# Cross-attention of a decoder layer: two heads weighed in column halves, softmax sums on POOL, new order of work

## The chip, the cores and the metric

The kernel runs on one core of one Trainium2 chip. A core has TensorE (PE: matrix products; its weight loads are listed as PEld), VectorE (DVE), ScalarE (ACT), GpSimd (POOL) and SyncE (SP, which here only issues DMAs). Each engine runs its own instructions in order; they meet at semaphores. The metric is the device time in microseconds of one execution.

## The reference

One decoder layer over `x` of 16 x 224 x 512, with 750 context tokens per batch item: self-attention, cross-attention, then a quantised feed-forward part. The change touches cross-attention alone (`_rms` below is the root-mean-square norm of a head of 64 numbers):

```
x  = x + self_attention(layernorm(x))                 # 16 heads of 32
q  = _rms(layernorm(x) @ wq.T) -> 16 heads x 224 x 64
k  = _rms(ctx @ wk.T)          ->  4 heads x 750 x 64
v  =      ctx @ wv.T           ->  4 heads x 750 x 64
scores = q @ k.T                                      # four q heads share one k, v head
out    = softmax(scores, over the 750 tokens) @ v     # 16 heads x 224 x 64
x  = x + out @ wo.T                                   # 1024 -> 512
x  = x + ffn(layernorm(x))
```

## The kernel before, in words

The program runs stage after stage: self-attention, query projection (it writes `qn` to memory), `cross_attention` (line 952 on), feed-forward. The parts of `cross_attention` are these.

**Batches and slots.** There are 16 batches (`NB`). Each is done in 8 slots (`U`), one for each pair of query heads. A slot holds 2 heads x 224 queries = 448 columns. The 750 context tokens lie in 6 tiles of 125 tokens (`CT`, `CW`), so scores stand with the tokens on the partitions: 125 x 448. Every slot does:

- "m0" to "m3": rough scores (L1250, products of 512 and 238 columns) and their maximum on DVE (L1435), always for the next slot. "x": `spread_max` on PE (L1257) and `shift` on DVE (L1440, L1442) put the negative maxima beside the queries in `q_max`.
- "s0" to "s5": `scores` on PE (L1267 with the high part, L1268 with the low part and the maximum), then `exponent` on ACT (L1343) into one of the `RING` buffers `expo`.
- "w0" to "w5": `weigh_values` on PE (L1279). The stationary operand is 128 columns wide: 64 columns of values and 64 columns of ones, so that one product gives the weighed values in one half of the partitions and the softmax sum, 64 times over, in the other half. The data are plain fp32, for which the trace shows two MATMULs for each call; F32R data show one. The steps w3 to w5 run in the slot after.
- "n0" to "n2": `quotients`. ACT takes Ln and Exp of the sums (L1351, L1352), DVE refines the reciprocal (L1452, L1453) and multiplies (L1455), ACT rounds the high part (L1357), DVE takes the low part (L1460). All of them have 64 partitions x 448 columns.

**Pieces.** The rest is cut into pieces, which `PIECES` spreads over the places p0 to p5 of each slot: "kv" projects keys and values of a context tile of the next batch (12 products of 512 columns, then ACT, then POOL squares the keys and makes the low part of a later context tile, L1501); "km", "kr", "ks" norm the keys on DVE (`scale_keys` L1412: two instructions a piece); "kt" and "qt" turn keys and queries (4 transposes each, then ACT, then DVE); "wo" is the output product of one half of the queries (24 products of 512 columns, then DVE adds the residual). The banks for them are two, taken in turn (`take_bank`): a piece waits until the reader of the piece two before has finished.

**Order.** `walk` goes through `ORDER`, the same list for PE, ACT, DVE and POOL. Each engine picks from it what it has to do, in this order, and nothing is reordered. `steps` unrolls the first and the last batch and loops over the 14 between. `first` does the pieces of batch 0 before any slot, `last` what is left at the end. SP loads by slot (`CTX_LOADS`, `Q_LOADS`).

Self-attention is not changed, but it holds a form that is of use: its `weigh_values` (L486, L489) writes four heads into four groups of 32 columns of the array, each product with its own output partitions.

## Time and profile before

| what | us |
|---|---|
| median of 3 runs (lowest, highest) | 4003.81 (3997.95, 4004.77) |
| the profiled execution's own time | 4006.89 |
| its span in the trace | 4004.9 |
| of it before the first slot of cross-attention | 1257.0 |
| cross-attention, first `spread_max` to last residual | 1257.0 to 3034.9 |
| of it the 14 batches of the loop | 1354.4 to 2923.6 |
| feed-forward after it | 970.0 |

The times of the table below the span are places on the trace's axis, which starts at the first instruction. A PE busy time counts pipelined matmuls with their modelled ends, so two matmuls in a row overlap in it; how much of the engine one takes is read from the distance between starts. The timeline merges neighbours of one line into one row with a count.

### The profile page before, as it was taken

Reading aid. Unit: us, or ns where it says so; the run is one execution under the profiler, and the core shown is the slowest. Engines: PE = TensorE matmul, PEld = TensorE weight load, DVE = VectorE, ACT = ScalarE, POOL = GpSimd, SP = SyncE. Lnnn points to the kernel's source line nnn. Section 1 sums busy time; section 2 is a strip of 40 time slices with the busy share of each in tenths; the row PEclk is TensorE's granted clock in tenths of the full one; section 3 lists DMA queues with packets and bytes.
Section 4 is the critical chain, followed back from the end, with each engine's and each line's share of the span. In section 5 each row is a group of like instructions: output and inputs, shape, how many; then the busy total and the mean of one; then the engine's idle time right before and its main releaser. Section 6 shows DMA issues by size and latency. Waiting matters only on the chain. (4 is left out here: it accounts for less than half of the span.)

```text
span 4004.9 us, 54718 instructions
## 1 busy us (share of the span) xinstructions
PE 3359.7 (84%) x15392; PEld 2435.4 (61%) x15392; DVE 2597.3 (65%) x4511; ACT 1959.2 (49%) x4273; POOL 552.8 (14%) x526
## 2 busy tenths in 40 slices
PE   3777778786967999999999999999992899992399
PEld 2555556564755666666666666666661688771287
DVE  5666666664754666666666666766675665777853
ACT  2544444454543445544444454544443333766763
POOL 1222222231331001101110000101100110000000
PEclk9899999997988999999999999999996899996699
DMA  1000000001332111111111111111104445788874
GB/s 56 24 15 28 28 28 28 14 24 55 121 121 63 34 41 31 41 35 43 35 43 41 38 36 33 41 33 43 37 15 162 148 152 174 256 277 320 295 259 157
DMA packets 289058, 342.87 MB, mean 86 GB/s; under 512 B 137760, under 2 KB 162336, under 8 KB 287776
## 3 DMA queue, kind: packets, MB, share of 16 engines
...
q14 instruction: 77, 0.63, 0.1%
...
## 5 line engine op out<-in xcount | busy, mean ns | idle before, releaser
L1279 PE MATMUL b_pv<-b_expo,b_v 125*128 125x448 f32 x1536 | 697.1, 546 | 0.0
L1435 DVE TENSOR_REDUCE b_neg_max<-b_max 112x1 fp32r<-112x750 f32 x512 | 480.7, 939 | 325.8 <-PE b_max L1250 319.9
L1343 ACT ACTIVATE b_expo<-b_score 125x448 f32<-125x448 f32 x768 | 415.1, 540 | 543.4 <-PE b_score L1268 410.3
L1267 PE MATMUL b_score<-b_qs,b_k_high 128*125 128x448 f32 x768 | 455.2, 593 | 28.1 <-DVE b_q_max L1442 27.8
L1250 PE MATMUL b_max<-b_k_high,b_qs 128*112 128x512 f32 (+1 forms) x1024 | 294.0, 369 | 14.2 <-DVE b_neg_max L1435 14.1
L1279 PEld LDWEIGHTS b_pv<-b_expo,b_v 125*128 125x128 f32 x1536 | 260.0, 192 | 64.1 <-issue 29.0
L1268 PE MATMUL b_score<-b_q_max,b_k_low 68*125 68x448 f32 x768 | 285.2, 371 | 0.0
L67 PE MATMUL d_prod<-f_wd_high,f_d_ot_high 128*128 128x512 f32 x336 | 132.8, 395 | 140.4 <-DVE f_d_ot_low L2334 140.3
L543 ACT ACTIVATE a_prob<-a_prob,a_neg_max 112x112 f32<-112x112 f32 (+1 forms) x512 | 215.3, 424 | 48.3 <-DVE a_inv_total L659 47.3
L1267 PEld LDWEIGHTS b_score<-b_qs,b_k_high 128*125 128x125 f32 x768 | 144.8, 189 | 149.4 <-issue 115.6
L709 POOL TENSOR_TENSOR a_prob<-a_prob,a_inv_total 112x448 f32<-112x448 f32 (+1 forms) x128 | 164.6, 1306 | 478.4 <-DVE a_inv_total L659 478.4
L1250 PEld LDWEIGHTS b_max<-b_k_high,b_qs 128*112 128x112 f32 x1024 | 168.5, 180 | 93.3 <-DVE b_neg_max L1435 47.1
L67 PE MATMUL b_piece<-b_wkv_high,b_cpair_high 128*125 128x512 f32 x384 | 183.9, 479 | 40.8 <-POOL b_cpair_low L1501 38.5
L1268 PEld LDWEIGHTS b_score<-b_q_max,b_k_low 68*125 68x125 f32 x768 | 146.6, 191 | 86.7 <-issue 84.5
L1501 POOL TENSOR_TENSOR b_cpair_low<-b_craw,b_cpair_high 128x500 fp32r<-128x500 f32 x96 | 121.8, 1275 | 547.5 <-ACT b_cpair_high L1307 546.6
L1507 POOL TENSOR_TENSOR b_square<-b_kv 125x256 f32<-125x256 f32 x96 | 60.0, 625 | 989.2 <-ACT b_kv L1314 989.2
L531 ACT ACTIVATE a_qt_high<-a_shared 128x224 fp32r<-128x224 f32 x64 | 22.9, 357 | 339.4 <-PE a_shared L437 339.4
L1918 ACT ACTIVATE f_g_out<-g_prod 128x512 f32<-128x512 f32 x168 | 99.9, 594 | 175.4 <-PE g_prod L69 174.3
L67 PE MATMUL a_shared<-a_wqkv_high,a_xnt_high 128*112 128x512 f32 x384 | 177.1, 461 | 5.5 <-DVE a_kpad_low L631 2.7
L68 PE MATMUL a_shared<-a_wqkv_high,a_xnt_low 128*112 128x512 f32 x384 | 166.1, 432 | 0.0
L69 PE MATMUL a_shared<-a_wqkv_low,a_xnt_high 128*112 128x512 f32 x384 | 164.3, 428 | 0.0
L1314 ACT ACTIVATE b_kv<-b_piece 125x512 f32<-125x512 f32 x96 | 57.4, 597 | 215.4 <-PE b_piece L69 215.4
...
## 6 DMA issues: line engine op xcount, KB each, us to landing
b_q<-qn SPq DMA_DIRECT2D x512, 56.0 KB, 2.0
...
```

The lines of the kernel that those rows point to most:

```text
L67: pe.matmul(out, sh, mh, start=start, stop=False)
L68: pe.matmul(out, sl, mh, start=False, stop=False)
L69: return pe.matmul(out, sh, ml, start=False, stop=stop)
L543: act.activation(prob[g][:, h, c], prob[g][:, h, c], ACT.Exp, bias=neg_max[:, q, h:h + 1], scale=SCALE, accum_out=total[:, q, h:h + 1]).th ...
L709: pool.tensor_tensor(pr[:, :, c0:c1], pr[:, :, c0:c1], inv_total[:, q, :, None].broadcast_to([TQ, GH, c1 - c0]), ALU.mult).then_inc(prob_d ...
L1250: m = pe.matmul(max_bank[0:TQ, c0:c1], qs[:, h, q * TQ:(q + 1) * TQ], k_high[:, j, c0:c1], start=True, stop=True)
L1267: pe.matmul(bank, k_high[:, j, cols], qs[:, 2 * u:2 * u + 2, :].rearrange("p h t -> p (h t)"), start=True, stop=False)
L1268: pe.matmul(bank, k_low[:, j, cols], q_max[u % 2][:, :, :].rearrange("p h t -> p (h t)"), start=False, stop=True).then_inc(score_done, 1)
L1279: pe.matmul(pv_bank[u % 2][:, 0:2 * SEQ], v[:, t, j // 2, pair_, :].rearrange("p a d -> p (a d)"), expo[place(u, t)][:, :], start=t == 0, ...
L1343: act.activation(expo[place(u, t)][:, :], score_bank[t % 2][0:CW, 0:2 * SEQ], ACT.Exp).then_inc(exp_done, 1)
L1435: dve.tensor_reduce(neg_max[:, s:s + 1], max_bank[0:TQ, 0:CTX], AX.X, ALU.max, negate=True).then_inc(max_done, 1)
L1501: pool.tensor_tensor(cpair[n % 2][1][:, :, :], craw[n % 2][:, :, :], bits(cpair[n % 2][0][:, :, :]), ALU.subtract).then_inc(c_low, 1)
```

## The change

- `weigh_values`: the stationary operand is the 64 columns of values alone. Each step is two products of 224 columns, one for each head, into the lower and the upper half of the output partitions. There are no columns of ones any more; `v` holds one copy of the values.
- The softmax sums: POOL adds the six `expo` tiles of a slot into `summed` ("a1" to "a5", five additions of 125 x 448). A new PE step "z0" (`add_up`) multiplies `summed` by 64 columns of ones, again as two products of 224 columns in two halves. The ring grows from 4 to 8 buffers, and `exponent` also waits until POOL has read the buffer.
- The quotients are then 128 partitions x 224 columns instead of 64 x 448. The high part and the low part ("l0") are taken two slots after the scores.
- `ORDER` is new: the steps w3, w4, w5 stand together, and w0, w1, w2. DVE has a list of its own, `DVE_ORDER`.
- The output product is cut in four steps of 12 products: the half of `wo` that needs slots 0 to 3 in slots 5 and 7 of the same batch, the other half in slots 1 and 2 of the next batch; DVE adds four times instead of twice. The rows of `wo` are laid out to fit.
- `PIECES` and the loads are spread anew. `key_root` is cut in two, with its refinement in the first `scale_keys`; turning keys waits for its own third of the scaled keys alone. The split of the values ("sv") is a piece on ACT.

```diff
...
-        RING = 4
+        RING = 8
...
+        v = sb("v", [CW, CT, KVH, XD])
+        ones = sb("ones", [CW, XD])
         q2 = [sb(f"q2_{i}", [TQ, NQ, 2, 2, XD]) for i in range(4)]
...
-        excess = sb("excess", [P, 2 * SEQ])
-        attn = sb("attn", [P, 2 * SEQ])
+        summed = [sb(f"summed{i}", [CW, 2 * SEQ]) for i in range(2)]
+        recip = sb("recip", [P, SEQ])
+        excess = sb("excess", [P, SEQ])
+        attn = sb("attn", [P, SEQ])
...
-        PIECES = [[("kt", 3), ("kt", 4), None, None, ("kt", 5), ("wo", 0)],
-                  [("wo", 1), None, None, None, None, ("kv", 0)],
-                  [("km", 0), ("qt", 6), ("kv", 1), None, ("km", 1), ("kv", 2)],
-                  [("km", 2), ("qt", 7), None, None, ("kv", 3), None],
-                  [("km", 3), None, ("qt", 0), ("kv", 4), ("km", 4), ("kv", 5)],
-                  [("km", 5), ("kr", 0), ("ks", 0), ("ks", 1), ("ks", 2), ("qt", 1)],
-                  [("kt", 0), ("kt", 1), None, ("kt", 2), None, ("qt", 2)],
-                  [("qt", 3), ("qt", 4), None, ("qt", 5), None, None]]
-
-
+        PIECES = [[("kt", 3), ("kt", 4), ("kt", 5), ("sv", 1), ("kv", 0), None],
+                  [("qt", 6), ("wo", 0), ("km", 0), ("kv", 1), None, None],
+                  [("qt", 7), ("wo", 1), ("km", 1), ("kv", 2), None, None],
+                  [("km", 2), ("kv", 3), ("qt", 0), ("kv", 4), ("km", 3), None],
+                  [("kv", 5), ("km", 4), ("km", 5), ("kr", 0), ("qt", 1), ("kr", 1)],
+                  [("ks", 0), ("ks", 1), ("wo", 2), ("ks", 2), ("qt", 2), None],
+                  [("kt", 0), ("kt", 1), ("kt", 2), ("sv", 0), ("qt", 3), None],
+                  [("qt", 4), ("wo", 3), None, ("qt", 5), None, None]]
         def next_batch(kind, n):
-            return kind in ("kv", "km", "kr", "ks") or (kind == "kt" and n < 3) or (kind == "qt" and n < 6)
-
-
-        CTX_LOADS = {0: (0, 1, 2, 3), 3: (4, 5)}
-        Q_LOADS = {0: ((0, 6),), 1: ((0, 7),), 2: ((1, 0),), 3: ((1, 1),), 4: ((1, 2), (1, 3)), 6: ((1, 4), (1, 5))}
-
-
-
-
-        ORDER = ("m0 s0 p0 w3 s1 m1 p1 w4 s2 m2 w5 n0 p2 "
-                 "s3 m3 n1 w0 p3 s4 x s5 w1 n2 p4 w2 p5").split()
+            return kind in ("kv", "km", "kr", "ks") or (kind == "kt" and n < 3) or (kind == "qt" and n < 6) or (kind == "sv" and n == 0)
+
+
+        CTX_LOADS = {0: (0, 1, 2, 3), 2: (4,), 3: (5,)}
+        Q_LOADS = {0: ((0, 7), (1, 0)), 1: ((1, 1),), 2: ((1, 2),), 3: ((1, 3),), 4: ((1, 4), (1, 5)), 5: ((1, 6),)}
+
+
+        ORDER = ("m0 a5 s0 l0 p0 s1 m1 w3 w4 w5 a1 p1 m2 s2 p2 s3 a2 z0 m3 n0 s4 a3 p3 s5 a4 x "
+                 "p4 w0 w1 w2 p5").split()
+        DVE_ORDER = "m0 l0 m1 p0 m2 p1 m3 p2 x n0 p3 p4 p5".split()
...
+        def walk(b, u, front, back, do, order=ORDER):
             last_unit = (b, u - 1) if u else (b - 1, U - 1)
             next_unit = (b, u + 1) if u < U - 1 else (b + 1, 0)
-            for o in ORDER:
+            for o in order:
...
                         continue
-                    if kind == "wo":
...
                         do[kind](*next_unit, n)
-                elif kind == "n" or (kind == "w" and n >= CT - 3):
+                elif kind == "l":
+                    if u > 1 or back:
+                        do[kind](*((b, u - 2) if u > 1 else (b - 1, u + U - 2)), n)
...
+        def output_step(n):
+
+            return (1, n, 2 + n) if n < 2 else (0, n - 2, n - 2)
...
+                pe.wait_ge(k_scaled, at(b, 3, c + 1))
                 bank = take_bank(("kt", n), kt_low, at(b, 6, n + 1))
...
-            def output(b, q):
-                pe.wait_ge(attn_low, at(b, U, U))
-                bank = take_bank(("wo", q), wo_read, at(b, 2, q + 1))
-                for k in range(NWO):
+            def output(b, n):
+                half, q, i = output_step(n)
+                pe.wait_ge(attn_low, at(b, U, 4 * half + 4))
+                bank = take_bank(("wo", n), wo_read, at(b, 4, i + 1))
+                for k in range(4 * half, 4 * half + 4):
                     m = split_matmul(pe, bank[0:TQ, 0:D], [t[:, k, q * TQ:(q + 1) * TQ] for t in attnt],
-                                     [t[:, k, :] for t in wo], k == 0, k == NWO - 1)
+                                     [t[:, k, :] for t in wo], k % 4 == 0, k % 4 == 3)
                 m.then_inc(wo_done, 1)
...
-                pair_ = slice(0, 2) if j % 2 == 0 else slice(1, 3)
-                pe.matmul(pv_bank[u % 2][:, 0:2 * SEQ], v[:, t, j // 2, pair_, :].rearrange("p a d -> p (a d)"),
-                          expo[place(u, t)][:, :], start=t == 0, stop=t == CT - 1).then_inc(ring_used, 1)
-
-            do = {"s": scores, "m": rough_scores, "x": spread_max, "w": weigh_values,
+                for h in range(2):
+                    m = pe.matmul(pv_bank[u % 2][h * XD:(h + 1) * XD, 0:SEQ], v[:, t, j, :],
+                                  expo[place(u, t)][:, h * SEQ:(h + 1) * SEQ], start=t == 0, stop=t == CT - 1)
+                m.then_inc(ring_used, 1)
+
+            def add_up(b, u, _):
+
+                pe.wait_ge(summed_done, summed_to(b, u, CT - 1))
+                for h in range(2):
+                    m = pe.matmul(pv_bank[u % 2][h * XD:(h + 1) * XD, SEQ:2 * SEQ], ones[:, :],
+                                  summed[u % 2][:, h * SEQ:(h + 1) * SEQ], start=True, stop=True)
+                m.then_inc(total_done, 1)
+
+            do = {"s": scores, "m": rough_scores, "x": spread_max, "w": weigh_values, "z": add_up,
                   "wo": output, "kv": project, "kt": turn_k, "qt": turn_q}
...
+                    act.wait_ge(ring_used, at(b, 48, i - RING + 1))
+                    act.wait_ge(summed_done, summed_to(b, (i - RING) // CT, (i - RING) % CT))
                 act.activation(expo[place(u, t)][:, :], score_bank[t % 2][0:CW, 0:2 * SEQ], ACT.Exp).then_inc(exp_done, 1)
...
-            def quotients(b, u, part):
-                j = u // 2
-                out, sums = rows(j)
-                if part == 0:
-                    act.wait_ge(ring_used, at(b, 48, 6 * u + 6))
-                    wait(act, attn_done, at(b, U, u))
-                    own.done(act.activation(recip[sums, :], pv_bank[u % 2][sums, 0:2 * SEQ], ACT.Ln))
-                    act.activation(recip[sums, :], recip[sums, :], ACT.Exp, scale=-1.0).then_inc(recip_done, 1)
-                if part == 2:
-                    act.wait_ge(attn_done, at(b, U, u + 1))
-                    wait(act, wo_done, at(b - 1, 2, 2))
-                    k = (j // 2) * XG + 2 * (u % 2)
-                    act.activation(attnt[0][out, k:k + 2, :], attn[out, :].rearrange("p (h t) -> p h t", h=2),
-                                   ACT.Copy).then_inc(attn_high, 1)
+            def reciprocals(b, u, _):
+                act.wait_ge(total_done, at(b, U, u + 1))
+                wait(act, attn_done, at(b, U, u))
+                own.done(act.activation(recip[:, :], pv_bank[u % 2][:, SEQ:2 * SEQ], ACT.Ln))
+                act.activation(recip[:, :], recip[:, :], ACT.Exp, scale=-1.0).then_inc(recip_done, 1)
+
+            def high_attn(b, u, _):
+                act.wait_ge(attn_done, at(b, U, u + 1))
+                wait(act, wo_done, at(b - 1, 4, 2 * (u // 4) + 2))
+                act.activation(attnt[0][:, u, :], attn[:, :], ACT.Copy).then_inc(attn_high, 1)
...
+            def key_root(b, part):
+                if part == 0:
+                    dve.wait_ge(mean_done, at(b, CT, CT))
+                    dve.tensor_scalar(mean_sq[:, :], mean_sq[:, :], 1.0 / XD, RMS_EPS, ALU.mult, ALU.add).then_inc(var_done, 1)
...
+                if n == 0:
+                    dve.wait_ge(var_done, at(b, 1, 1))
+                    dve.wait_ge(root_done, at(b, 1, 1))
+                    refine_root(dve, own, k_root[:, :], mean_sq[:, :], newton[:, :])
                 wait(dve, kt_done, at(b - 1, 6, 6))
                 for t in (2 * n, 2 * n + 1):
...
-            def quotients(b, u, part):
-                j = u // 2
-                out, sums = rows(j)
-                bank = pv_bank[u % 2]
-                if part == 1:
-                    dve.wait_ge(recip_done, at(b, U, u + 1))
-                    own.done(dve.tensor_tensor(excess[sums, :], bank[sums, 0:2 * SEQ], recip[sums, :], ALU.mult))
-                    own.done(dve.scalar_tensor_tensor(excess[out, :], excess[sums, :], -2.0, recip[sums, :], ALU.add, ALU.mult))
-                    wait(dve, attn_low, at(b, U, u))
-                    dve.scalar_tensor_tensor(attn[out, :], excess[out, :], -1.0, bank[out, 0:2 * SEQ], ALU.mult,
-                                             ALU.mult).then_inc(attn_done, 1)
-                if part == 2:
-                    dve.wait_ge(attn_high, at(b, U, u + 1))
-                    k = (j // 2) * XG + 2 * (u % 2)
-                    dve.tensor_tensor(attnt[1][out, k:k + 2, :], attn[out, :].rearrange("p (h t) -> p h t", h=2),
-                                      bits(attnt[0][out, k:k + 2, :]), ALU.subtract).then_inc(attn_low, 1)
-
...
+            def quotients(b, u, _):
+                dve.wait_ge(recip_done, at(b, U, u + 1))
+                own.done(dve.tensor_tensor(excess[:, :], pv_bank[u % 2][:, SEQ:2 * SEQ], recip[:, :], ALU.mult))
+                own.done(dve.scalar_tensor_tensor(excess[:, :], excess[:, :], -2.0, recip[:, :], ALU.add, ALU.mult))
+                wait(dve, attn_low, at(b, U, u))
+                dve.scalar_tensor_tensor(attn[:, :], excess[:, :], -1.0, pv_bank[u % 2][:, 0:SEQ], ALU.mult,
+                                         ALU.mult).then_inc(attn_done, 1)
+
+            def low_attn(b, u, _):
+                dve.wait_ge(attn_high, at(b, U, u + 1))
+                dve.tensor_tensor(attnt[1][:, u, :], attn[:, :], bits(attnt[0][:, u, :]), ALU.subtract).then_inc(attn_low, 1)
+
...
+                bank = piece_bank[BANK[("wo", n)]]
+                dve.wait_ge(wo_done, at(b, 4, i + 1))
+                if half == 0 and q == 0:
                     dve.wait_ge(res_in, at(b, 16, 16))
                     wait(dve, x2_out, at(b, 16, 0))
-                dve.tensor_tensor(xout[:, q, :], piece_bank[BANK[("wo", q)]][0:TQ, 0:D], xres[:, q, :], ALU.add).then_inc(wo_read, 1)
-
-            do = {"m": maximum, "x": shift, "n": quotients, "wo": residual, "km": mean_squares,
+                if half == 1:
+                    dve.wait_ge(wo_read, at(b, 4, q + 1))
+                before = xres if half == 0 else xout
+                dve.tensor_tensor(xout[:, q, :], bank[0:TQ, 0:D], before[:, q, :], ALU.add).then_inc(wo_read, 1)
+
+            do = {"m": maximum, "x": shift, "n": quotients, "l": low_attn, "wo": residual, "km": mean_squares,
                   "kr": key_root, "ks": scale_keys, "kt": low_k, "qt": low_q}
...
-                walk(b, u, front, back, do)
+                walk(b, u, front, back, do, DVE_ORDER)
...
+            def add_exponentials(b, u, t):
+
+                pool.wait_ge(exp_done, at(b, 48, 6 * u + t + 1))
+                if t == 1:
+                    wait(pool, total_done, at(b, U, u - 1))
+                    first_, second = expo[place(u, 0)], expo[place(u, 1)]
+                else:
+                    pool.wait_ge(summed_done, summed_to(b, u, t - 1))
+                    first_, second = summed[u % 2], expo[place(u, t)]
+                pool.tensor_tensor(summed[u % 2][:, :], first_[:, :], second[:, :], ALU.add).then_inc(summed_done, 1)
+
+            do = {"kv": squares, "a": add_exponentials}
...
-        "cross_wo_t": a["L0_xattn_wo"].T.reshape(2, 2, XG, XD, D).transpose(1, 3, 0, 2, 4).reshape(P, 2 * XG, D),
+        "cross_wo_t": a["L0_xattn_wo"].T.reshape(2 * XG, P, D).transpose(1, 0, 2),
         "q_norm_w": a["L0_xattn_q_norm_w"], "k_norm_w": a["L0_xattn_k_norm_w"],
...
```

## Rows read from the trace of the kernel before

**Rows 1.** Page of the kernel before: busy time of each engine, share of the span.

```profile
PE 3359.7 (84%) x15392; PEld 2435.4 (61%) x15392; DVE 2597.3 (65%) x4511; ACT 1959.2 (49%) x4273; POOL 552.8 (14%) x526
```

**Rows 2.** Windows view, the fourteen middle batches: length, busy us per engine, clock, DMA.

```profile
1354.40:2923.60 1569.20, 1505.92 (x6161) 1011.21 (x6160) 1044.88 (x1569) 769.23 (x1429) 158.26 (x168) 0.99 0.15 38
```

**Rows 3.** Waits of PE in 1354.4 to 2923.6 us: total, times, longest.

```profile
PE b_score L1267 <- DVE b_q_max L1442: 24.0, 28, 1.1
PE b_piece L1220 <- DVE b_kn L1412: 15.6, 14, 1.1
PE b_piece L67 <- DVE b_attnt_low L1460: 10.7, 14, 0.8
```

**Rows 4.** One line's instructions, 1354.4 to 2923.6 us: first and last start.

```profile
L1321 ACT ACTIVATE b_k_root<-b_mean_sq x14: 222/222/223, 1436.7 to 2893.6; 125x24 f32<-125x24 f32 x14
```

**Rows 5.** Timeline of PE, one slot: start, length, instruction, count.

```profile
2012.34 0.51 PE L1250 MATMUL b_max<-b_k_high,b_qs 128*112 128x512 f32 x2
2012.69 0.92 PE L1279 MATMUL b_pv<-b_expo,b_v 125*128 125x448 f32 x2
...
2015.90 0.37 PE L1257 MATMUL b_piece<-b_eye,b_neg_max 112*4 112x448 f32 x1
2016.10 0.37 PE L1267 MATMUL b_score<-b_qs,b_k_high 128*125 128x448 f32 x1
2016.31 0.37 PE L1268 MATMUL b_score<-b_q_max,b_k_low 68*125 68x448 f32 x1
2016.52 1.67 PE L1279 MATMUL b_pv<-b_expo,b_v 125*128 125x448 f32 x4
```

**Rows 6.** Timeline of PE in self-attention, four heads side by side.

```profile
499.69 0.39 PE L68 MATMUL a_shared<-a_wqkv_high,a_xnt_low 128*112 128x512 f32 x1
499.92 0.40 PE L69 MATMUL a_shared<-a_wqkv_low,a_xnt_high 128*112 128x512 f32 x1
500.24 0.59 PE L486 MATMUL a_shared<-a_early,a_v 112*32 112x224 f32 x8
500.64 0.38 PE L489 MATMUL a_shared<-a_late,a_v 112*32 112x112 f32 x8
500.95 0.49 PE L67 MATMUL a_shared<-a_wqkv_high,a_xnt_high 128*112 128x512 f32 x1
501.27 0.40 PE L68 MATMUL a_shared<-a_wqkv_high,a_xnt_low 128*112 128x512 f32 x1
```

**Rows 7.** Groups by line and shape, DVE: busy us, mean ns, idle before.

```profile
L1435 DVE TENSOR_REDUCE b_neg_max<-b_max 112x1 fp32r<-112x750 f32 x512 | 480.7, 939 | 325.8 <-PE b_max L1250 319.9
...
L1453 DVE SCALAR_TENSOR_TENSOR b_excess<-b_excess,b_recip 64x448 f32<-64x448 f32 x128 | 80.1, 626 | 4.4
...
L1412 DVE TENSOR_TENSOR b_kn<-b_kv,b_k_root 125x512 f32<-125x512 f32 x96 | 61.3, 679 | 0.0
...
L1440 DVE CAST b_q_max<-b_qs 64x448 fp32r<-64x448 f32 x128 | 48.8, 381 | 2.0
...
L671 DVE TENSOR_TENSOR a_attnt_low<-a_shared,a_attnt_high 128x224 fp32r<-128x224 f32 x64 | 24.8, 387 | 23.8 <-ACT a_attnt_high L557 23.5
```

**Rows 8.** Timeline of PE around the keys, then the windows view there.

```profile
2003.69 0.57 PE L1250 MATMUL b_max<-b_k_high,b_qs 128*112 128x512 f32 x2
2005.34 0.47 PE L1267 MATMUL b_score<-b_qs,b_k_high 128*125 128x448 f32 x1 [1.08 <-DVE b_q_max L1442]
...
2007.12 0.95 PE L1220 MATMUL b_piece<-ident,b_kn 125*128 125x125 f32 x4 [1.11 <-DVE b_kn L1412]
...
2008.00:2010.00 2.00, 2.00 (x5) 1.14 (x4) 1.42 (x2) 0.68 (x1) 0.00 (x0) 0.50 0.63 232
```

**Rows 9.** POOL and DVE: one group, then the timeline of both at 1961 us.

```profile
L1501 POOL TENSOR_TENSOR b_cpair_low<-b_craw,b_cpair_high 128x500 fp32r<-128x500 f32 x96 | 121.8, 1275 | 547.5 <-ACT b_cpair_high L1307 546.6
...
1961.03 1.26 POOL L1501 TENSOR_TENSOR b_cpair_low<-b_craw,b_cpair_high 128x500 fp32r<-128x500 f32 x1
...
1962.10 0.68 DVE L1453 SCALAR_TENSOR_TENSOR b_excess<-b_excess,b_recip 64x448 f32<-64x448 f32 x1
```

85 lines of the change are left out of this document (38 added, 47 removed).

## The prediction

> **What bounds the kernel now.** I read the page first [rows 1]: PE is busy for 84% of the span, DVE 65%, ACT 49%, POOL 14%. The windows view then says where [rows 2]: in the fourteen middle batches of cross-attention PE is busy in 1505.9 of 1569.2 us, DVE in 1044.9, ACT in 769.2, POOL in 158.3. So these 1569 us are PE's, and what PE does less of in them is time gained, unless a wait takes its place. One line that occurs once in a batch gives the period: 14 starts from 1436.7 to 2893.6 us, 13 periods, 112.1 us each [rows 4].
>
> Busy time hides short waits, since matmuls overlap in it. So I count what PE must stream, by distances between starts. Two MATMULs of the weighing last 0.92 us and four last 1.67 [rows 5], so two more cost 0.75: one costs 0.375 and a step (two) 0.75. The two score products cost 0.21 and 0.20, a pair of rough products 0.35, the spread 0.20 [rows 5]. A slot: 6 x 0.75 = 4.50, 6 x 0.41 = 2.46, 4 x 0.35 = 1.40, 0.20, together 8.56 us. The pieces of a batch: a product of 512 columns comes every 0.23 us [rows 6], so 6 projections of 12 take 16.6 and the output (48) 11.0; by columns a transpose of 112 takes 0.375/4, so 8 query pieces of four take 3.0 and 6 key pieces 2.5. A batch is 8 x 8.56 + 33.1 = 101.6 us; the other 10.5 of the 112.1 are waits of PE and its slower clock. The waits that show as idle [rows 3] are 24.0 + 15.6 + 10.7 us over 14 batches, 3.6 a batch, all on DVE and all around the keys and the output product. The clock: after two idle stretches of 1.08 and 1.11 us the granted clock is 0.50, that is 1.2 of 2.4 GHz, at 2008 to 2010 us [rows 8]. It costs some 1.7 us a batch, if it lasts for about 3.4 us: the mean of 0.99 over the middle batches [rows 2] leaves 1% of 112 us as the least.
>
> **The weighing.** The question that decides is whether two products in two halves of the columns run side by side. No row of before shows halves of 64 in fp32, but self-attention shows four groups of 32, in fp32 and with 224 columns too: its eight MATMULs (4 heads, two each) start at 500.24 and the next line starts at 500.64 [rows 6]. One alone streams for half of 0.375 = 0.19 us, eight in a row would be 1.50; they took 0.40, which is two. So all four heads ran at once. I take 0.38 us for a step of two heads (bounds: 0.38, and 0.75 if the halves take turns).
>
> A visit to this form costs something at both ends. From L69 at 499.92 to L68 at 501.27 are 1.35 us [rows 6]. Off go two full products (0.46), the first group of eight (0.38) and the second with half the columns (0.19); 0.32 us stay for going in and out. The new order makes three visits a slot (w3-w5, z0, w0-w2). The Trainium skill has the rule (TensorEngine Tiling (Array Packing), "Key Properties"): changing the tiling mode drains TensorE. By that rule alone a visit for every step would eat most of the gain, and the trace agrees with a cost for each visit, 0.32 us by rows 6.
>
> A slot then costs 6 + 1 steps x 0.38 = 2.66 and 3 x 0.32 = 0.96, 3.62 us in place of 4.50: 0.88 less. Between free visits (0) and ones that cost twice this, the slot gains 1.84 or loses 0.08. I take 0.32, since it is measured on the same form. Eight slots of 7.68 and 33.1 of pieces are 94.5 us for a batch.
>
> **POOL.** An addition of 500 columns takes 1.275 us [rows 9]; 448 columns are 1.14, five are 5.7 us in a slot of some 13. POOL was busy for 10% there, so with them it is at about 55%. In slot 0 it has also two low parts first and another with a square behind: 3 x 1.28 + 0.6 + 5.7 = 10.1 us of work in a slot of 13. Cover: z0 stands in the middle of the next slot, 6 us or more after a5 can start, and the ring of 8 lets ACT run two exponents further than one slot. I cost it at 0; without cover, a late a5 would hold z0 and the products behind it for up to 2.5 us once a batch, 35 us in all.
>
> **DVE and ACT.** Four DVE instructions a slot of 64 x 448 at 0.62 us [rows 7] become 128 x 224, for which 0.387 stands [rows 7]: 0.9 us less; two more residual additions cost 0.17 a slot (0.68 each by size). ACT saves about 0.6 us a slot. Neither is the bound; it counts only where PE waits for them.
>
> **The places where PE will wait.** The rough products have one bank: each waits for the maximum before it, 0.94 us on DVE [rows 7] and some 0.5 of products and hand-over, 1.5 us apart. I follow both lists through each slot, with 0.05 us between DVE instructions.
>
> From x, DVE does the shift (0.62, with the copy of 0.38 ahead of it), three quotients (1.3), the pieces of p3 to p5, then m0 (0.94). PE does p4, w0-w2 (1.46), p5, m0, s0, p0, s1, and then m1 waits for DVE's m0. Without pieces DVE is at x + 3.35 and PE at x + 2.85. Waits at m1: slot 0 0.95 (a query piece on DVE, one key piece on PE), slot 1 0 (a projection covers), slot 2 0.25, slot 3 0.6, slot 4 0, slot 5 0.9, slot 6 2.45 (ks2 with 1.36 us and a query piece stand ahead of m0 on DVE), slot 7 1.2. At x, m3 is DVE's alone for 1.5 us while PE has s4, s5 and p3: 0.4 us in slots 0, 4, 5 and 6; a projection at p3 covers the others. The sum is 6.35 + 1.6, so 8.0 us. The idle stretch in slot 6 stays, so I leave the drop of the clock in, 1.7. Gone are the waits for the output's low part (0.8 a batch: it is taken two slots later) and for all the keys together (1.1), and slot 5 and 7 have an output product to fill them.
>
> **Contention.** DVE's L1453 reads two buffers of SBUF. At 1962.10 us it took 0.68, while POOL's instruction of 1961.03 was still running to 1962.29 [rows 9]; its mean is 0.626. So one overlap cost 0.05 us. The far end is that such an instruction waits until POOL's is over: POOL's additions fill 45% of a slot (5.7 of 12.7), half an addition (0.57) is left on average, 0.26 us for each of the two a slot with two SBUF inputs (L1453, L1460), 16 x 0.26 = 4.2 us a batch. I take 0.5, nearest to the measured 0.05 at each. The Trainium skill (SBUF — State Buffer, "SBUF: two separate sides") says that DVE with two SBUF inputs and GpSimd lock each other out for a whole instruction. By that rule the sum would be that of rival 2; the trace agrees with a delay, of 0.05 us only.
>
> **The sum.** A middle batch: 94.5 + 8.0 + 1.7 + 0.5 = 104.7 us, 7.4 less than 112.1; x 14 = 104. The first batch gains 8 x 0.88 = 7 and takes in two half output products (2 x 2.8 = 5.6): 1. The last gains 7, its own two halves replace the ones of the tail, and the quotients at its end are shorter by 1: 8. Together 113 us. The profiled execution took 4006.9, so 3894; the median of the runs shown is 3.1 below it: **3891 us**. Nearly all of it (113) is the step on PE; the new spread only keeps the waits from growing.
>
> **The rivals.**
>
> 1. *The waits go.* If pieces fill DVE's tail better than my slot by slot count, the waits of PE sink to 4 us a batch: 94.5 + 4 + 1.7 = 100.2, 11.9 less; x 14 + 9 = 176, 3828 us. For it: DVE loses work and ring 8 loosens ACT. Against: m0 stands last in DVE's tail, behind two pieces in slots 5 to 7.
> 2. *DVE's tail and the port.* The far end of the contention, 3.7 us more a batch, x 15 = 55: 3946; with one more drop of the clock a batch (1.7 x 15 = 26) 3972. For it: five additions a slot where there were none; the tail is already longer than PE's. Against: 0.05 us in the trace.
> 3. *The halves take turns* (slower). A step stays at 0.75, and there are seven and three visits: 7 x 0.75 + 0.96 = 6.21 in place of 4.50, 1.71 more a slot. Longer groups on PE cover the waits at m1 up to 1.1 us in each slot, so of 8.0 about 3 stay: 94.5 + 8 x 2.59 + 3 + 1.7 = 119.9, 7.8 more a batch; x 14 = 109 and some 14 in the outer two: 4127 us. It decides from a step of 0.51 us on: there 8 x 7 x 0.13 eats the 7.4. For it: the form with 64 columns is shown nowhere, the one with 32 is. Against: 0.40 us for eight [rows 6].
>
> **How the numbers follow.** Forecast 0.52, with its own range of 3850 to 3925 (waits of 5.5 to 10 us a batch, POOL's 35); rival 1 0.18; rival 2 0.20; rival 3 0.06; the rest, 0.04, is a loss that I don't see or a wash. The range of 8 in 10 reaches into both neighbours: 3810 to 3975. About 0.2% (8 us) is what a measurement of this kernel tells from no change. Faster 0.90 (forecast, rival 1 and all of rival 2), the same 0.03, slower 0.07.
>
> **What would show it.** In the profile of the changed kernel: three `b_pv` steps in a row at 0.38 us each, two MATMULs of each head starting within 0.02 us of the other's; if the second head's start comes 0.19 or 0.38 later, rival 3. A gap of 0.15 us on each side of such a group. The period by the once-a-batch line: 104.7, PE idle before `b_max` on `b_neg_max` in slots 5 to 7. POOL at 50 to 60%, no wait of PE on `b_summed`. DVE's `b_excess` and `b_attnt_low` with two SBUF inputs at 0.39 to 0.42 us; at 0.6 it is rival 2. The prediction is wrong if the group costs other than 3.6 us a slot, or if PE loses under 6 or over 14 us in a batch.

## The result, and the profile after

| | us |
|---|---|
| median before, runs beside the new kernel | 4003.02 |
| median after (lowest, highest) | 3955.16 (3951.27, 3957.29) |
| ratio, with its 95% interval | 0.9878 (0.9863 to 0.9894) |
| the profiled execution of after, its span | 3957.29, 3954.8 |
| forecast | 3891 |

The change gains 48 us, and the forecast was 112. The direction is right. By size it is wrong: 3955 lies outside the forecast's own range of 3850 to 3925 and only inside the wide one (3810 to 3975), and more than half of the gain went elsewhere. The page of after begins like this (busy us of each engine, share of the span, instructions):

```profile
PE 3238.0 (82%) x17440; PEld 2360.8 (60%) x17440; DVE 2597.3 (66%) x4543; ACT 1834.1 (46%) x4273; POOL 1315.5 (33%) x1166
```

Against [rows 1] POOL has 763 us more, from the additions. DVE is busy for just as long as before, to the tenth of a microsecond, though its four quotient instructions of a slot became shorter by the forecast's count. That is the first sign. The windows view shows the fourteen middle batches, and the line that occurs once a batch shows the period (columns as in [rows 2, 4]):

```profile
1355.00:2884.10 1529.10, 1397.01 (x7954) 944.17 (x7953) 1047.44 (x1597) 657.86 (x1429) 827.01 (x729) 0.98 0.16 40
```
```profile
L1340 ACT ACTIVATE b_k_root<-b_mean_sq x14: 222/223/223, 1427.8 to 2846.8; 125x24 f32<-125x24 f32 x14
```

The middle batches take 1529.1 us instead of 1569.2, 40 less; the forecast was 104. The other 10 us of the 50 between the two spans lie outside them, where 9 were forecast. The period is (2846.8 - 1427.8) / 13 = 109.15 us, against 112.1 before and 104.7 forecast. So the question is where 4.5 us of each batch went.

PE's timeline shows the new weighing (start, length, instruction, count; in brackets the idle time before it and who ended it):

```profile
1889.84 0.36 PE L1275 MATMUL b_score<-b_q_max,b_k_low 68*125 68x448 f32 x1
1890.42 0.37 PE L1264 MATMUL b_piece<-b_eye,b_neg_max 112*4 112x448 f32 x1 [0.22 <-DVE b_neg_max L1451]
1891.15 0.57 PE L1237 MATMUL b_piece<-ident,b_q 112*128 112x112 f32 x4 [0.36 <-DVE b_k_low L1437]
1891.66 1.36 PE L1286 MATMUL b_pv<-b_expo,b_v 125*64 125x224 f32 x12
1892.94 0.59 PE L1257 MATMUL b_max<-b_k_high,b_qs 128*112 128x512 f32 x2
1893.37 0.36 PE L1274 MATMUL b_score<-b_qs,b_k_high 128*125 128x448 f32 x1
...
1895.74 0.59 PE L1257 MATMUL b_max<-b_k_high,b_qs 128*112 128x512 f32 x2 [0.98 <-DVE b_neg_max L1451]
```

Twelve MATMULs, three steps of two heads, start at 1891.66 and the next line starts 1.28 us later. Three steps at 0.38 us are 1.14; had the halves taken turns it would be 2.25. So both heads run at once, as the four did in [rows 6]. What costs time is the last row: PE stands 0.98 us idle before the rough products, because DVE has not read the bank. DVE and POOL at that place:

```profile
1889.43 0.94 DVE L1451 TENSOR_REDUCE b_neg_max<-b_max 112x1 fp32r<-112x750 f32 x1 [0.83 <-PE b_max L1257]
1890.29 0.72 DVE L1437 SCALAR_TENSOR_TENSOR b_k_low<-b_piece,b_k_weight,b_k_high 64x500 fp32r<-64x500 f32 x1
1890.93 1.22 DVE L1456 CAST b_q_max<-b_qs 64x448 fp32r<-64x448 f32 x1
1892.16 0.62 DVE L1458 TENSOR_TENSOR b_q_max<-b_piece,b_own_tile 4x448 fp32r<-4x448 f32 x1
...
1894.74 0.94 DVE L1451 TENSOR_REDUCE b_neg_max<-b_max 112x1 fp32r<-112x750 f32 x1
...
1888.32 4.83 POOL L1537 TENSOR_TENSOR b_summed<-b_summed,b_expo 125x448 f32<-125x448 f32 x4 [5.33 <-ACT b_expo L1364]
```

The copy of the queries (L1456) takes 1.22 us here, where [rows 7] had 381 ns for it. All the while POOL runs four additions in a row, from 1888.32 to 1893.15; the third of them starts at 1890.76, just ahead of the copy. Everything behind the copy on DVE is 0.84 us later, down to the maximum of 1894.74 for which PE waits. The groups by line and shape say how common that is (busy us, mean ns, idle time before). They cover the middle batches of after:

```profile
L1456 DVE CAST b_q_max<-b_qs 64x448 fp32r<-64x448 f32 x113 | 93.0, 823 | 0.4
L1465 DVE SCALAR_TENSOR_TENSOR b_excess<-b_excess,b_recip 128x224 f32<-128x224 f32 x112 | 77.7, 693 | 3.8
...
L1472 DVE TENSOR_TENSOR b_attnt_low<-b_attn,b_attnt_high 128x224 fp32r<-128x224 f32 x112 | 62.6, 559 | 16.4 <-ACT b_attnt_high L1375 13.7
...
L1464 DVE TENSOR_TENSOR b_excess<-b_pv,b_recip 128x224 f32<-128x224 f32 x112 | 43.9, 392 | 3.5
L1467 DVE SCALAR_TENSOR_TENSOR b_attn<-b_excess,b_pv 128x224 f32<-128x224 f32 x112 | 43.3, 386 | 3.8
```

L1464 and L1467 read one operand from a PE bank and take the 0.39 us that the forecast had. L1465 and L1472 are of the same size but read both operands from SBUF: 0.69 and 0.56 on average. The copy reads one and writes one in SBUF, and takes 0.82. An average hides two kinds here: over the whole span L1465 lies between 391 and 1404 ns, with a median of 393, so it is free in most slots and held for a whole instruction of POOL in some. Last, the waits of PE in the same stretch (total us, times, longest), one of the longest kind on PE's timeline, and the windows view of the stretch behind it:

```profile
PE b_max L1257 <- DVE b_neg_max L1451: 94.4, 70, 2.4
PE b_piece L1264 <- DVE b_neg_max L1451: 14.2, 56, 0.3
PE b_piece L1226 <- DVE b_qs L1444: 13.4, 14, 1.9
```
```profile
1991.83 0.48 PE L1257 MATMUL b_max<-b_k_high,b_qs 128*112 128x512 f32 x1 [2.10 <-DVE b_neg_max L1451]
```
```profile
1992.90:1996.30 3.40, 3.40 (x18) 2.33 (x15) 1.35 (x3) 0.68 (x1) 0.00 (x0) 0.50 0.00 0
```

The waits of [rows 3] on `q_max` and on the output's low part are gone, and a larger one on the maximum has come. Turning keys (L1226) still waits, no longer for the scaled keys but for the reader of its bank, DVE's L1444. At 1991.83 us PE has just been idle for 2.10 us, and from 1992.9 to 1996.3 its granted clock is 0.50, 1.2 of 2.4 GHz. That costs half of 3.4 us, 1.7, once a batch.

### The profile page after: what moved, and what is told of

It reads as the page before. It is cut to its first block and busy times, and to the rows that moved or that the text cites. A ratio compares the mean times of both kernels' runs of the same rounds, so it can differ in the third digit from the quotient of the medians.

```text
span 3954.8 us, 61545 instructions
## 1 busy us (share of the span) xinstructions
PE 3238.0 (82%) x17440; PEld 2360.8 (60%) x17440; DVE 2597.3 (66%) x4543; ACT 1834.1 (46%) x4273; POOL 1315.5 (33%) x1166
## 5 line engine op out<-in xcount | busy, mean ns | idle before, releaser
L1537 POOL TENSOR_TENSOR b_summed<-b_summed,b_expo 125x448 f32<-125x448 f32 x512 | 623.3, 1217 | 379.6 <-ACT b_expo L1364 353.1
L1364 ACT ACTIVATE b_expo<-b_score 125x448 f32<-125x448 f32 x768 | 406.0, 543 | 571.1 <-PE b_score L1275 556.7
L1257 PE MATMUL b_max<-b_k_high,b_qs 128*112 128x512 f32 (+1 forms) x1024 | 305.3, 380 | 109.2 <-DVE b_neg_max L1451 109.0
L1286 PE MATMUL b_pv<-b_expo,b_v 125*64 125x224 f32 x3072 | 358.2, 370 | 0.0
L1257 PEld LDWEIGHTS b_max<-b_k_high,b_qs 128*112 128x112 f32 x1024 | 149.5, 180 | 254.6 <-DVE b_neg_max L1451 153.4
L1274 PE MATMUL b_score<-b_qs,b_k_high 128*125 128x448 f32 x768 | 296.9, 387 | 0.3 <-DVE b_q_max L1458 0.2
L1275 PE MATMUL b_score<-b_q_max,b_k_low 68*125 68x448 f32 x768 | 284.3, 370 | 0.0
L1286 PEld LDWEIGHTS b_pv<-b_expo,b_v 125*64 125x64 f32 x3072 | 201.8, 139 | 117.6 <-issue 57.7
L67 PE MATMUL b_piece<-b_wkv_high,b_cpair_high 128*125 128x512 f32 x384 | 155.6, 405 | 44.5 <-POOL b_cpair_low L1518 39.0
L1537 POOL TENSOR_TENSOR b_summed<-b_expo 125x448 f32<-125x448 f32 x128 | 146.5, 1144 | 120.1 <-ACT b_expo L1364 120.0
L67 PEld LDWEIGHTS d_prod<-f_wd_high,f_d_ot_high 128*128 128x128 f32 x336 | 63.5, 189 | 156.6 <-DVE f_d_ot_low L2362 143.8
```

The lines of the kernel that those rows point to most:

```text
L67: pe.matmul(out, sh, mh, start=start, stop=False)
L1257: m = pe.matmul(max_bank[0:TQ, c0:c1], qs[:, h, q * TQ:(q + 1) * TQ], k_high[:, j, c0:c1], start=True, stop=True)
L1274: pe.matmul(bank, k_high[:, j, cols], qs[:, 2 * u:2 * u + 2, :].rearrange("p h t -> p (h t)"), start=True, stop=False)
L1275: pe.matmul(bank, k_low[:, j, cols], q_max[u % 2][:, :, :].rearrange("p h t -> p (h t)"), start=False, stop=True).then_inc(score_done, 1)
L1286: m = pe.matmul(pv_bank[u % 2][h * XD:(h + 1) * XD, 0:SEQ], v[:, t, j, :], expo[place(u, t)][:, h * SEQ:(h + 1) * SEQ], start=t == 0, stop ...
L1364: act.activation(expo[place(u, t)][:, :], score_bank[t % 2][0:CW, 0:2 * SEQ], ACT.Exp).then_inc(exp_done, 1)
```

## The experiments

**1. Does contention take the missing time?** The first kernel leaves POOL its place, its waits and its number of instructions, but an addition does almost nothing: it leaves out 444 of its 448 columns, so the softmax sums are not summed up (`summed` is filled with ones at the start).

```diff
-pool.tensor_tensor(summed[u % 2][:, :], first_[:, :], second[:, :], ALU.add)
+pool.tensor_tensor(summed[u % 2][:, 0:4], first_[:, 0:4], second[:, 0:4], ALU.add)
```

> The changed kernel, but POOL adds 4 columns of each tile in place of 448 (the softmax sums are then not summed up; every semaphore and every other instruction stays). Theory C (contention): the 5 us that a batch takes beyond my forecast come from DVE's instructions waiting while POOL's additions run, since their time stands at the end of a slot ahead of the next maximum. Then the copy of the queries goes from 0.81 back to 0.38 us, the second quotient from 0.68 and the low part from 0.56 to 0.39, the batch period from 109.1 to about 104, the time to some 3885. Rival O (order): DVE's list is too long by itself between x and m1, contention lies beside other waits. Then the instructions get shorter too, but the time stays within 10 us of 3955.

Measured: 3873.75 us, ratio 0.9676 (0.9660 to 0.9692), 81 us below after. Its once-a-batch line, the groups of DVE over the whole span, and its waits of PE in the 13 periods from 1422.2 to 2774.2 us:

```profile
L1340 ACT ACTIVATE b_k_root<-b_mean_sq x14: 222/223/224, 1422.2 to 2774.2; 125x24 f32<-125x24 f32 x14
```
```profile
L1465 DVE SCALAR_TENSOR_TENSOR b_excess<-b_excess,b_recip 128x224 f32<-128x224 f32 x128 | 71.5, 558 | 4.4
...
L1472 DVE TENSOR_TENSOR b_attnt_low<-b_attn,b_attnt_high 128x224 fp32r<-128x224 f32 x128 | 49.9, 390 | 26.3 <-ACT b_attnt_high L1375 22.9
...
L1456 DVE CAST b_q_max<-b_qs 64x448 fp32r<-64x448 f32 x128 | 48.2, 377 | 0.5
```
```profile
PE b_max L1257 <- DVE b_neg_max L1451: 47.2, 60, 1.4
```

The copy is back at 377 ns and L1472 at 390. L1465 still takes 558, since POOL's other work, the low parts of the context, is still there. The period is 104.0, 5.15 below after. By all its rows PE waits 75.2 us here and 121.6 in the 13 periods of after: 3.6 a batch. The longest wait is 1.4 us, and the mean clock of the 13 periods is 1.00 instead of 0.98: the half-clock stretch is gone, which is the other 1.6. In the loop nothing but the width of POOL's additions differs. Nor does somebody wait for their results: PE never does in after, and ACT's waits on `b_summed` are 8.6 us in the 13 periods of after and 17.8 with the short additions. So contention by the additions costs the new kernel 81 us; what POOL's low parts do to L1465 comes on top.

**2. Which of DVE's instructions carries it?** Three kernels, one for each way out. Copy by ACT ("c", just ahead of m2, with a semaphore for which PE waits ahead of the scores), the rest as in after:

```diff
+act.activation(q_max[u % 2][0:XD, :, :], bits(qs[0:XD, 2 * u:2 * u + 2, :]), ACT.Copy)
-dve.tensor_copy(q_max[u % 2][0:XD, :, :], bits(qs[0:XD, 2 * u:2 * u + 2, :]))
```

> The changed kernel with the copy of the queries into q_max (0.81 us on DVE in the changed kernel, between m3 and the product with the spread maxima) moved to ACT, in the middle of the slot, with a semaphore of its own. POOL's additions stay. Theory C: the copy is the dearest of the lengthened ones and stands on the path from x to m1; some 0.5 us a slot in seven of eight slots is 3.5 us a batch, the time about 3900. Rival O: the copy lies beside PE's spread product either way and its length decides nothing, the time 3940 to 3955. If ACT becomes late with exponents instead, the time is above 3955.

Measured: 3909.55 us, 0.9764 (0.9748 to 0.9781): 46 us less than after. Again the mean clock is 1.00, so up to half of the 46 is the clock drop (1.6 x 14 = 22). The 46 us are what the whole copy costs on DVE, with the 0.38 us that it takes when free. How much of the 81 is the hold of the copy alone was not run in this order; experiment 3 shows it for the kernel before.

The quotients later in the slot ("q0" behind m0, no longer in the tail between x and m0), the copy left on DVE. In the list of the other engines "l0" moves behind m1 too (not shown):

```diff
-DVE_ORDER = "m0 l0 m1 p0 m2 p1 m3 p2 x n0 p3 p4 p5".split()
+DVE_ORDER = "m0 q0 m1 l0 p0 m2 p1 m3 p2 x p3 p4 p5".split()
```

> The changed kernel with the three quotients on DVE moved from behind the shift (end of the slot, ahead of the next m0) to behind m0 of the slot after, where the group w3 to w5 gives DVE time; the low part follows m1. POOL's additions and the copy stay on their engines, so the instructions stay as long as they are. If the wait of PE at m1 is what the lengthened instructions cost, taking 1.5 us of them (0.39 + 0.68 + 0.39) out of the stretch between x and m0 gives most of it back: 3 to 4 us a batch, about 3900. If contention costs in another way (POOL's chain or the exponents), the time stays near 3955.

Measured: 3881.80 us, 0.9693 (0.9677 to 0.9709), period 104.8, faster than the 3900 expected. Its groups of DVE:

```profile
L1465 DVE SCALAR_TENSOR_TENSOR b_excess<-b_excess,b_recip 128x224 f32<-128x224 f32 x128 | 112.4, 878 | 4.4
...
L1456 DVE CAST b_q_max<-b_qs 64x448 fp32r<-64x448 f32 x128 | 106.7, 834 | 0.5
...
L1428 DVE TENSOR_TENSOR b_kn<-b_kv,b_k_root 125x512 f32<-125x512 f32 x96 | 79.0, 864 | 1.0
...
L1472 DVE TENSOR_TENSOR b_attnt_low<-b_attn,b_attnt_high 128x224 fp32r<-128x224 f32 x128 | 57.7, 450 | 6.0 <-ACT b_attnt_high L1375 6.0
```

Here three of the held instructions are longer than in after (878 against 672 ns over the whole span, 834 against 823, the keys 864 against 686), one is shorter (450 against 551), DVE is busy for 2623.4 us instead of 2597.3, and still the kernel is 73 us faster. So it is not the time that DVE loses that counts, but where: between x and m0 DVE is what PE waits for, while behind m0 PE has the products of s0 and s1 and a piece to do. Both together, late quotients and short additions:

> The late quotients with POOL adding 4 columns in place of 448 (the sums are then not summed up). It tells what contention still costs once the quotients stand at a place with time to spare. If it is covered there: 3865 to 3882, the same as with the full additions. If the two are independent, the 82 us of the short additions come on top of the 73 of the late quotients: about 3800.

Measured: 3839.10 us, 0.9583 (0.9567 to 0.9599), between the two times that were expected. With the quotients out of the tail, contention costs 3881.8 - 3839.1 = 43 us instead of 81, so the order takes back 38 of it. The other 35 of its 73 us have nothing to do with contention by the additions: with short additions in both, it gains 3873.8 - 3839.1 = 35 too.

**3. Is it the additions alone, without the rest of the change?** The kernel before, with the five additions of 125 x 448 a slot on POOL, on buffers of their own that nobody reads:

```diff
+pool.tensor_tensor(scratch[2][:, :], scratch[0][:, :], scratch[1][:, :], ALU.add).then_inc(added, 1)
```

> The kernel before with one thing added: POOL makes five additions of 125 x 448 a slot on buffers of its own, paced by the exponents (their result is not used). Nobody waits for them. Theory C: DVE's copy goes from 0.38 to about 0.8 us and the second quotient and the low part (64 x 448 there) from 0.62 to 0.8 to 0.9, and the time rises by 20 to 60 us over 4003, since PE already waits for the shifted queries in one slot of a batch. Rival O: the instructions may get longer, but the time moves by less than 10 us.

Measured: 4100.83 us, 1.0246 (1.0229 to 1.0263), 95 us slower than before, where 20 to 60 were expected. Then about the same time on POOL but mostly without reading: each addition replaced by one of four columns and a memset of 125 x 1300.

```diff
+pool.tensor_tensor(scratch[2][:, :], scratch[1][:, :], scratch[1][:, :], ALU.add).then_inc(added, 1)
+pool.memset(scratch[0][:, :], 1.0).then_inc(added, 1)
```

> The kernel before with five pairs a slot on POOL in the places where the earlier run had five additions: an addition of 4 columns, which carries the wait, and a memset of 125 x 1300, an instruction of about the same length as those additions (128 x 896 took 0.83 us in the trace of before, so some 1.2 us) that writes SBUF and reads nothing. If DVE's instructions with two SBUF inputs wait for POOL's reads, the second quotient and the low part stay near 0.65 us here; the copy, which has one input and runs at more than one element a cycle, may still go up to 0.8. The time is then 4003 to 4050. If DVE waits for any instruction of POOL, all three get as long as with the additions (0.94, 0.83, 0.84) and the time goes to 4100.

Measured: 4059.93 us, 1.0140 (1.0123 to 1.0157), 57 us slower than before, 10 above what was expected if the copy alone is held. The groups of the two, first with additions (its lines are two further down than those of before), then with memsets, DVE's and the one of POOL, and a small one of DVE in before, beside additions and beside memsets:

```profile
L1455 DVE SCALAR_TENSOR_TENSOR b_excess<-b_excess,b_recip 64x448 f32<-64x448 f32 x128 | 118.6, 927 | 4.4
L1462 DVE TENSOR_TENSOR b_attnt_low<-b_attn,b_attnt_high 64x448 fp32r<-64x448 f32 x128 | 107.0, 836 | 27.1 <-ACT b_attnt_high L1359 23.7
L1442 DVE CAST b_q_max<-b_qs 64x448 fp32r<-64x448 f32 x128 | 103.1, 805 | 2.0
...
L1454 DVE TENSOR_TENSOR b_excess<-b_pv,b_recip 64x448 f32<-64x448 f32 x128 | 79.5, 621 | 8.9 <-ACT b_recip L1354 5.5
...
L1414 DVE TENSOR_TENSOR b_kn<-b_kv,b_k_root 125x512 f32<-125x512 f32 x96 | 61.6, 683 | 0.0
```
```profile
L1442 DVE CAST b_q_max<-b_qs 64x448 fp32r<-64x448 f32 x128 | 106.7, 833 | 2.0
...
L1455 DVE SCALAR_TENSOR_TENSOR b_excess<-b_excess,b_recip 64x448 f32<-64x448 f32 x128 | 80.1, 626 | 4.4
...
L1462 DVE TENSOR_TENSOR b_attnt_low<-b_attn,b_attnt_high 64x448 fp32r<-64x448 f32 x128 | 79.4, 620 | 27.8 <-ACT b_attnt_high L1359 24.3
...
L1519 POOL MEMSET b_scratch<- 125x1300 f32 x640 | 756.6, 1182 | 0.0
```
```profile
L1402 DVE TENSOR_SCALAR b_mean_sq<-b_mean_sq 125x24 f32<-125x24 f32 x16 | 2.7, 169 | 0.0
...
L1404 DVE TENSOR_SCALAR b_mean_sq<-b_mean_sq 125x24 f32<-125x24 f32 x16 | 10.1, 632 | 0.0
...
L1404 DVE TENSOR_SCALAR b_mean_sq<-b_mean_sq 125x24 f32<-125x24 f32 x16 | 12.7, 795 | 0.0
```

Beside additions the copy (381 ns before, now 805), L1455 (626, now 927) and L1462 (620, now 836) are longer. Beside memsets of about the same length (1182 ns) the copy still is (833), while both instructions with two SBUF inputs stand at 626 and 620. L1454, which reads a bank, is 621 ns in both. A fourth form goes with the copy: L1404, once a batch, has one SBUF input and two constants, and goes from 169 ns to 632 beside additions and 795 beside memsets (in after it is L1417, with 692). So two different holds are seen: what POOL writes is enough to hold the copy and L1404, and only what POOL reads holds L1455 and L1462. An instruction with two SBUF inputs is not always the one that is held: scaling the keys (L1414) takes 683 ns beside the additions, 679 before. With memsets 57 of the 95 us stay, so in the kernel before the larger part comes from what a write alone holds.

The Trainium skill (SBUF — State Buffer, "SBUF: two separate sides") has this rule: the port pair that DVE and GpSimd share is locked for a whole instruction, and DVE wants it in its two-port modes, or with two SBUF inputs against a GpSimd instruction that reads SBUF. The traces agree in which kind of POOL instruction holds which of DVE's; that the copy and L1404 run in a two-port mode no run here shows.

**4. Does the number of visits matter?** The order of after with the weighing steps apart, as they stood before; seven visits a slot instead of three:

```diff
-"m0 a5 s0 l0 p0 s1 m1 w3 w4 w5 a1 p1 m2 s2 p2 s3 a2 z0 m3 n0 s4 a3 p3 s5 a4 x p4 w0 w1 w2 p5"
+"m0 a5 s0 l0 p0 w3 s1 m1 a1 p1 w4 s2 m2 w5 p2 s3 a2 z0 m3 n0 w0 s4 a3 p3 s5 a4 x w1 p4 w2 p5"
```

> The changed kernel with the six weighing steps put back to their old places between scores and maxima, so that PE goes into the form with two halves seven times a slot instead of three. At 0.32 us a visit four more cost 1.3 us a slot, 164 us in all; where PE waits for DVE's maximum in seven slots a batch, up to half of it is covered: 4035 to 4115. If a visit costs nothing that matters (rival: the 0.32 in self-attention is of its weight loads), the time is 3955 or below, since the steps then cover the waits for the maxima better.

Measured: 4014.58 us, 1.0027 (1.0015 to 1.0040): 59 us slower than after, and the whole gain is gone. It is less than the 80 to 160 that were expected. One lone step on PE's timeline:

```profile
1909.08 0.55 PE L1237 MATMUL b_piece<-ident,b_q 112*128 112x112 f32 x4
1909.56 0.60 PE L1286 MATMUL b_pv<-b_expo,b_v 125*64 125x224 f32 x4
1910.09 0.47 PE L1274 MATMUL b_score<-b_qs,b_k_high 128*125 128x448 f32 x1
1910.40 0.37 PE L1275 MATMUL b_score<-b_q_max,b_k_low 68*125 68x448 f32 x1
```

From transpose to step are 0.48 us (0.375 without a visit), from step to product 0.53 (0.38), from product to product 0.31 (0.21): 0.35 us more for one visit. In the sum of 13 periods, from 1432.4 to 2898.0, the period is 112.7 and PE waits 63.0 us, 4.8 a batch. Taking waits and the clock drop off, its own work is 106.3 us a batch against 98.2 in after, 8.1 for 32 visits, 0.25 each. Between 0.25 and 0.35 us, then. The waits shrink by 4.5 us a batch, since PE arrives later where it had to wait; that is why 32 more visits cost 3.6 a batch and not 8.

**5. Ways to a faster version.** Late quotients and the copy on ACT together:

> The late quotients and the copy of the queries on ACT together. If both act on the same wait at m1, the second gives less than alone (45 us alone): 3875 to 3895. If they add up fully: 3855. At 103 us a batch the wait at m1 is gone and the time does not fall further.

Measured: 3900.79 us, 0.9743 (0.9727 to 0.9760). That is 19 us slower than the late quotients alone on the same chip, so the two gains don't add; one turns into a loss. One theory was that the copy stands too early in ACT's order. It was moved from m2 to behind m3:

> The late quotients, and the copy of the queries on ACT at another place: not between p1 and the third exponent, but where ACT waits for the sums of z0 anyway. In the run with both, slot 0 took 11.7 us in place of 10.6, and PE waited for the low part of the keys; the theory is that the copy stood ahead of the keys' pieces on ACT. Then slot 0 goes back to 10.6 or below and the time to 3870 or less. If the copy on ACT costs through the exponents behind it wherever it stands, the time stays near 3900.

Measured: 3902.94 us, 0.9745 (0.9729 to 0.9762): no difference, the theory fell. Its trace has the plainest row of the hold, DVE's and POOL's timelines:

```profile
1986.15 0.39 DVE L1472 TENSOR_TENSOR b_excess<-b_pv,b_recip 128x224 f32<-128x224 f32 x1
1986.58 1.47 DVE L1473 SCALAR_TENSOR_TENSOR b_excess<-b_excess,b_recip 128x224 f32<-128x224 f32 x1
1988.18 0.39 DVE L1475 SCALAR_TENSOR_TENSOR b_attn<-b_excess,b_pv 128x224 f32<-128x224 f32 x1
...
1986.56 1.25 POOL L1527 TENSOR_TENSOR b_cpair_low<-b_craw,b_cpair_high 128x500 fp32r<-128x500 f32 x1 [1.86 <-ACT b_cpair_high L1329]
```

POOL started its first low part 0.02 us ahead, at 1986.56; it ends at 1987.81. DVE's L1473, 0.39 us when free like its neighbours, ends at 1988.05. So its own 0.39 us began at 1987.66, 0.15 us before POOL's recorded end, and until then it stood still. That is the general case: in after, 46 of L1465 and 99 of the copies begin beside a running instruction of POOL and are longer, and in each of them the free duration begins 0.13 to 0.15 us before that instruction's end. Next, the low part of the output moved to POOL too ("k0"), first with the copy on ACT, then with the copy on DVE:

```diff
+pool.tensor_tensor(attnt[1][:, u, :], attn[:, :], bits(attnt[0][:, u, :]), ALU.subtract).then_inc(attn_low, 1)
```

> As the run with both, and the low part of the output (attn minus its high part, two buffers in SBUF) on POOL instead of DVE. DVE loses 0.7 us a slot that it spends mostly waiting for POOL; POOL gains one instruction of about 0.6 us and waits for ACT's high part ahead of its second addition. Theory: 5 to 15 us faster than the run with both, if DVE still sets the pace; slower by up to 20, if POOL's chain gets late (z0 then waits for the sums).

> The late quotients and the low part of the output on POOL, the copy of the queries on DVE as in the changed kernel. With the copy on ACT this move gave 23 us. If it adds up here too: 3860. If the late quotients alone have already taken the wait away: 3880, no change.

Measured: 3877.39 us, 0.9686 (0.9670 to 0.9702), and 3877.21 us, 0.9677 (0.9661 to 0.9693). The first takes back the loss of the copy on ACT; neither can be told from the late quotients alone. The last kernel keeps the late quotients, the low part on POOL and the copy on DVE, but writes the copy as a maximum over an axis of length one, which is no copy in form:

```diff
-dve.tensor_copy(q_max[u % 2][0:XD, :, :], bits(qs[0:XD, 2 * u:2 * u + 2, :]))
+dve.tensor_reduce(q_max[u % 2][0:XD, :, :], bits(qs[0:XD, 2 * u:2 * u + 2, :])[:, :, :, None], AX.X, ALU.max)
```

> The run with the late quotients and the low part on POOL (3877 us), with the copy of the queries on DVE done as a maximum over an axis of length 1, one input and one element a cycle. In that run the copy took 0.83 us, 0.38 alone. If only the fast copy and instructions with two SBUF inputs wait for POOL, the new form takes 0.62 us whatever POOL does; 0.2 us a slot, half of them on the path: 3850 to 3872. If it waits for POOL as well, it takes 1.0 us or more and the time rises to 3885 or above.

Measured: 3875.54 us, 0.9681 (0.9665 to 0.9697). The group of it, and one that got longer:

```profile
L1428 DVE TENSOR_TENSOR b_kn<-b_kv,b_k_root 125x512 f32<-125x512 f32 x96 | 86.4, 942 | 1.0
...
L1456 DVE TENSOR_REDUCE b_q_max<-b_qs 64x448 fp32r<-64x448 f32 x128 | 77.1, 602 | 0.5
```

The copy takes 602 ns on average and 598 to 612 in all 128 cases, against 836 with the plain form. The total does not move beyond the intervals, where 3850 to 3872 was expected. Part of the time comes back elsewhere: scaling the keys (two SBUF inputs) went from 686 ns in after to 864 with the late quotients, and from there to 942.

## Why the prediction was right in direction and wrong in size

**The bound.** Right: the middle batches are PE's, and what PE does less of came out as time, 7.7 us a batch. That is counted thus. Before, in 13 periods, PE's listed waits are 58.6 us, 4.5 a batch, and the clock drop is 1.7: 112.1 - 6.2 = 105.9 of its own. After, the waits are 9.35 and the drop 1.6: 109.15 - 10.95 = 98.2. The forecast had 7.1 (101.6 to 94.5).

**The weighing.** Right: 0.38 us a step and three visits a slot. A visit was put at 0.32 and measures 0.25 to 0.35. Rival 3 (the halves take turns) is out by the twelve MATMULs in 1.28 us. Seven visits cost the whole gain, so going in and out weighs as the trace of self-attention had said. The Trainium skill (TensorEngine Tiling (Array Packing), "Key Properties") says that a change of the tiling mode drains TensorE; the trace agrees in so far as each visit costs.

**POOL's load.** Right: 827.0 of 1529.1 us, 54%, with 55% forecast, and among PE's waits on the sums there is none of weight. The cover held.

**Contention: the step that failed.** The term was 0.5 us a batch, its far end 4.2. It measures 5.15, ten times the value taken: 3.6 of waits, inside the far end, and 1.6 of clock, which stood in the sum only as a term of its own. Three things were wrong in the step.

- *The nearest row was misread.* In [rows 9] DVE's L1453 started at 1962.10 and POOL's instruction ended at 1962.29: only 0.19 us of overlap. 0.05 came out, and was read as the price of an overlap. By the 0.14 us that a held instruction begins ahead of POOL's recorded end, 0.05 is all that a full hold could give here. So the row was no evidence against the far end; it fits it. A row that tests a hold must have the other engine's instruction start shortly before and run on long after, like that of 1986.58 above.
- *The copy was not counted.* Only the two instructions with two SBUF inputs were. The copy (L1440 before, L1456 after) goes from 381 to 823 ns, 0.44 us in each of 8 slots, 3.5 us a batch of DVE's time; taking all of it off DVE gives 46 us. Once a batch L1417 is 0.5 us longer besides.
- *It was priced as time only.* It stands right ahead of the shift, in the tail between x and m0 that the forecast itself had as the place where PE waits for DVE. The slot count of the waits (0.95 in slot 0, 2.45 in slot 6) had this tail at its free durations.

Rival 2, "DVE's tail and the port", had a chance of 0.20, and comes nearest. What would have shown it, "at 0.6 it is rival 2", is what the groups show: 0.69 and 0.56. Its mechanism is half of what happened, since it too left out the copy. That its price (3946 to 3972) holds the measured 3955 is in part luck: it puts 55 to 81 us on a kernel of 3891, and the additions' contention is 81 us on one of 3874.

**The other waits, and the rest.** With short additions the period is 104.0, close to the 104.7 of the sum. But that rests on two errors that cancel. The waits that PE lists are then 75.2 / 13 = 5.8 a batch and the clock doesn't drop, where 8.0 + 1.7 = 9.7 stood in the sum: 3.9 too much. (The waits named as gone did go; the step had none on the reader of a bank of the pieces, and the one of L1226 is 13.4 us in 14 batches of after.) And PE's own work is 98.2 where 94.5 stood: 3.7 too little. This is a second step that failed. Set against after itself, waits and contention together are 9.35 where 8.5 stood and the clock 1.6 where 1.7 stood, so PE's own work is the largest gap between that sum and the measured batch. The forecast had such a rest in hand and let it fall: of the 10.5 us of before that were not stream, it placed 3.6 and 1.7, and 5.2 had no place. Part of it can be read off. Ahead of a wait, the last product is shown with its full length (L1275 at 1889.84, 0.36 us) though the next could start 0.2 us after it; so, as an estimate, about 0.16 us of each wait hide under a busy row. The experiment with short additions has 164 such waits in 13 batches: 12.6 x 0.16 = 2.0 us. Visits at 0.35 instead of 0.32 are 0.7. One microsecond of it stays without a place.

**The outer batches and the total.** The 10 us outside the middle batches answer the 9 forecast. The 104 of the middle ones became 40: 14 x (112.1 - 104.7) against 14 x (112.1 - 109.15) = 41.

**What stays open.** Why the copy on ACT, worth 46 us in the order of after, costs 19 in the one with late quotients. The period is 1.1 us longer. In most batches slot 0 takes 11.7 us against 10.6, but with the late quotients alone it takes 11.6 in four of thirteen too, and slot 5 is longer by 0.25 in each batch. In slot 0 DVE's quotient then runs beside POOL's pair of low parts, as at 1986.58; that this is the cause was not tested. The kernel with late quotients is 119 us faster than the one before on its chip, instead of 48; the low part and the copy recast give no more that can be measured.
